# ScalarE normalises the rows in the first stage, with a shorter rank scan and another order of routing, scatters and keys at its end

## The edit

ScalarE writes the normalised rows `hs` (`f_norm`) and, for groups 4 to 7, `xh` (`x_norm`), as scale times x plus a bias; GpSimd computes the bias (minus mean times scale) beside the scale. The scan of the rank counts runs over the batches of its own call and one carried column instead of all 32 batches. The fifth group's routing (call 2) begins right after its logits, and other work of VectorE, the last slot update and the statistics of group 6 among it, follows it. GpSimd's powers stand at other places among the scatters, and PE and ScalarE do nearly all keys after the logits.

```diff
-        gs = sb("gs", [128, E, B])
+        counts = {n: (sb(f"chain{n}", [128, E, n + 1]), sb(f"gs{n}", [128, E, n + 1]), sb(f"gq{n}", [128, E, n + 1])) for n in (4, 8)}
...
+            def settle(ins):
+                own_pool[0] += 1
+                ins.then_inc(pool_own, 1)
+                pool.wait_ge(pool_own, own_pool[0])
+            def power(src, dst, rows, n, s_src, mid, s_dst, eps):
                 pool.wait_ge(A[s_src], n)
-                pool.tensor_tensor(mid[0:rows, :], src, eps[0:rows, :], ALU.add).then_inc(A[s_mid], 1)
-                pool.wait_ge(A[s_mid], n)
+                settle(pool.tensor_tensor(mid[0:rows, :], src, eps[0:rows, :], ALU.add))
                 pool.tensor_tensor(dst[0:rows, :], mid[0:rows, :], minus_half[0:rows, :], ALU.pow).then_inc(A[s_dst], 1)
...
             def x_power(g):
-                power(mvx[g % 2][:, :, 1], lrx[g % 2], 128, g + 1, "x_mv", "x_pw", lpx[g % 2], "x_rr", eps_ln)
+                power(mvx[g % 2][:, :, 1], lrx[g % 2], 128, g + 1, "x_mv", lpx[g % 2], "x_rr", eps_ln)
             def x_norm(g):
                 v = g % 2
                 pool.wait_ge(A["x_rr"], g + 1)
-                pool.tensor_tensor(msx[v][:, :], lrx[v][:, :], lrx[v][:, :], ALU.mult).then_inc(A["x_sq"], 1)
-                pool.wait_ge(A["x_sq"], g + 1)
-                pool.tensor_tensor(msx[v][:, :], msx[v][:, :], mvx[v][:, :, 1], ALU.mult).then_inc(A["x_ms"], 1)
-                pool.wait_ge(A["x_ms"], g + 1)
-                pool.tensor_tensor(msx[v][:, :], msx[v][:, :], eps_rms[:, :], ALU.add).then_inc(A["x_ep"], 1)
-                pool.wait_ge(A["x_ep"], g + 1)
+                settle(pool.tensor_tensor(msx[v][:, :], lrx[v][:, :], lrx[v][:, :], ALU.mult))
+                settle(pool.tensor_tensor(msx[v][:, :], msx[v][:, :], mvx[v][:, :, 1], ALU.mult))
+                settle(pool.tensor_tensor(msx[v][:, :], msx[v][:, :], eps_rms[:, :], ALU.add))
                 pool.tensor_tensor(rsx[v][:, :], msx[v][:, :], minus_half[:, :], ALU.pow).then_inc(A["x_rs"], 1)
...
             def f_power(g):
-                power(mvf[g % 2][:, :, 1], lrf[g % 2], 128, g + 1, "f_mv", "f_pw", lpf[g % 2], "f_rr", eps_ln)
+                v = g % 2
+                pool.wait_ge(A["f_mv"], g + 1)
+                pool.tensor_tensor(lpf[v][:, :], mvf[v][:, :, 1], eps_ln[:, :], ALU.add)
+                settle(pool.tensor_scalar(ngf[v][:, :], mvf[v][:, :, 0], -1.0, None, ALU.mult))
+                if g >= 2:
+                    pool.wait_ge(A["f_ln"], g - 1)
+                settle(pool.tensor_tensor(lrf[v][:, :], lpf[v][:, :], minus_half[:, :], ALU.pow))
+                pool.tensor_tensor(nmf[v][:, :], ngf[v][:, :], lrf[v][:, :], ALU.mult).then_inc(A["f_rr"], 1)
+            def x_shift(g):
+                v = g % 2
+                settle(pool.tensor_scalar(ngx[v][:, :], mvx[v][:, :, 0], -1.0, None, ALU.mult))
+                pool.wait_ge(A["x_rr"], g + 1)
+                pool.tensor_tensor(nmx[v][:, :], ngx[v][:, :], lrx[v][:, :], ALU.mult).then_inc(A["x_nm"], 1)
...
                 if LANES <= n - 6 < 2 * LANES:
+                    pool.wait_ge(A["x_ln"], n - 7)
                     x_power(n - 6)
+                    x_shift(n - 6)
                     x_norm(n - 6)
...
             scatter(1, 0, 14, 16)
             f_power(4)
-            scatter(1, 1, 8, 12)
+            scatter(1, 1, 8, 16)
             f_power(5)
-            scatter(1, 1, 12, 16)
+            scatter(2, 0, 16, 19)
             f_power(6)
-            scatter(2, 0, 16, 19)
+            scatter(2, 0, 19, 20)
+            scatter(2, 1, 16, 18)
             f_power(7)
-            scatter(2, 0, 19, 20)
-            scatter(2, 1, 16, 20)
+            scatter(2, 1, 18, 20)
...
+            def f_norm(g):
+                act.wait_ge(A["f_rr"], g + 1)
+                for b in range(G):
+                    last = act.activation(hs[:, g * G + b, :], xs[:, g * G + b, :], ACT.Identity, scale=lrf[g % 2][:, b:b + 1],
+                                          bias=nmf[g % 2][:, b:b + 1])
+                last.then_inc(A["f_ln"], 1)
+            def x_norm(g):
+                act.wait_ge(A["x_nm"], g - LANES + 1)
+                act.wait_ge(A["x_T"], g - 1)
+                act.wait_ge(A["sn"], g - 1 if g < LANES + 2 else 2 * LANES + g - 1)
+                for b in range(G):
+                    last = act.activation(xh[g % 2][:, b, :], xs[:, g * G + b, :], ACT.Identity, scale=lrx[g % 2][:, b:b + 1],
+                                          bias=nmx[g % 2][:, b:b + 1])
+                last.then_inc(A["x_ln"], 1)
...
+                if LANES <= n - 7 < 2 * LANES:
+                    x_norm(n - 7)
+                if live(n - LANES) and turn_of(n - LANES) == ITERS - 1:
+                    f_norm(group_of(n - LANES))
...
             sums_T(22)
+            f_norm(4)
+            f_keepT(4, upper(0))
             reset_gate(22)
             update_gate(22)
             candidate(22)
-            f_keepT(4, upper(0))
             sums_T(23)
             reset_gate(23)
+            router_exp(2, *CALLS[2])
             update_gate(23)
-            router_exp(2, *CALLS[2])
+            f_norm(5)
+            f_keepT(5, upper(1))
             candidate(23)
-            f_keepT(5, upper(1))
+            router_exp(3, *CALLS[3])
+            f_norm(6)
+            f_keepT(6, upper(2))
+            f_norm(7)
+            f_keepT(7, upper(3))
+            router_exp(4, *CALLS[4])
             act.wait_ge(A["s"], VISITS)
-            keys_out(0)
-            keys_out(1)
-            router_exp(3, *CALLS[3])
-            f_keepT(6, upper(2))
-            f_keepT(7, upper(3))
-            keys_out(2)
-            keys_out(3)
-            router_exp(4, *CALLS[4])
-            for u in range(4, len(units)):
+            for u in range(len(units)):
                 keys_out(u)
...
             sums(23)
+            f_turn2(4, upper(0))
             gates(22)
-            f_turn2(4, upper(0))
+            f_logits(4, upper(0))
             f_turn(21)
             sums_back(23)
-            f_logits(4, upper(0))
             gates(23)
             f_turn(22)
             f_turn2(5, upper(1))
+            ranks(2, bank[1])
             f_logits(5, upper(1))
-            ranks(2, bank[1])
             f_turn(23)
+            f_turn2(6, upper(2))
+            ranks(3, bank[3])
+            f_logits(6, upper(2))
+            f_turn2(7, upper(3))
+            f_logits(7, upper(3))
             keys(0)
             keys(1)
-            f_turn2(6, upper(2))
-            f_logits(6, upper(2))
-            ranks(3, bank[3])
-            f_turn2(7, upper(3))
-            f_logits(7, upper(3))
-            keys(2)
-            keys(3)
             ranks(4, bank[1])
-            for u in range(4, len(units)):
+            for u in range(2, len(units)):
                 keys(u)
...
             def x_stats(g):
+                if g >= 2:
+                    dve.wait_ge(A["x_rs"], g - 1)
                 stats(g, f"x_in{g}", 16, stx[g % 2], mvx[g % 2], "x_mv")
             def f_stats(g):
+                if g >= 2:
+                    dve.wait_ge(A["f_rr"], g - 1)
                 stats(g, "f_x", g + 1, stf[g % 2], mvf[g % 2], "f_mv")
...
-            def f_out(g):
-                dve.wait_ge(A["f_rr"], g + 1)
-                for b in range(G):
-                    last = dve.tensor_scalar(hs[:, g * G + b, :], xs[:, g * G + b, :], mvf[g % 2][:, b, 0:1], lrf[g % 2][:, b:b + 1],
-                                             ALU.subtract, ALU.mult)
-                last.then_inc(A["f_ln"], 1)
...
+                        ch, gs, gq = counts[n]
                         dve.tensor_tensor(ex(gmb), ex(gm[0]), ex(gv), ALU.add)
-                        step(dve.tensor_tensor(ex(gs), ex(gm[0]), ex(gv), ALU.add))
-                        step(dve.tensor_tensor_scan(flat(gp), flat(chain), flat(gs), 0.0, ALU.mult, ALU.add))
-                        dve.tensor_tensor(ex(gme), ex(gp), ex(gs), ALU.subtract).then_inc(f["pos"], 1)
+                        step(dve.tensor_tensor(gs[:, :, 1:n + 1], ex(gm[0]), ex(gv), ALU.add))
+                        step(dve.tensor_tensor_scan(flat(gq), flat(ch), flat(gs), 0.0, ALU.mult, ALU.add))
+                        dve.tensor_tensor(ex(gme), gq[:, :, 1:n + 1], gs[:, :, 1:n + 1], ALU.subtract).then_inc(f["pos"], 1)
+                        if c + 1 < len(CALLS):
+                            after = counts[CALLS[c + 1][1] - CALLS[c + 1][0]][1]
+                            dve.tensor_copy(after[:, :, 0:1], gq[:, :, n:n + 1])
...
-                if LANES <= n - 7 < 2 * LANES:
-                    x_out(n - 7)
-                if done is not None:
-                    f_out(group_of(done))
...
             values(23)
-            f_out(4)
             new_slots(21)
             updates(23)
             reset(22)
             new_input(22)
             f_add(21)
             f_keep_logits(4, upper(0))
+            r = routes[2]
```

(50 more changed lines are left out.)

## The computation

```python
# x: 32 x 128 x 128, ctx: 32 x 120 x 128, mask: 32 x 1 x 128 x 120
x = x + slot_attention(layernorm(x), ctx)   # 3 iterations: scores, softmax over the rows of x, updates, GRU cell
x = x + ffn_top2(layernorm(x))              # 8 experts, capacity 640 rows of all 4096, hidden 512
x = x + cross_attention(layernorm(x), ctx, mask)   # 16 heads of 8
x = x + ffn_top2_per_batch(layernorm(x))    # 8 experts, capacity 20 rows per batch, hidden 512

def layernorm(x): return (x - mean(x)) / sqrt(var(x) + 1e-5)

# routing of ffn_top2: softmax of x @ W_router.T + b, the two largest experts of a token;
# a token's row in its expert is the count of tokens before it that chose the same expert,
# and tokens past the capacity are dropped
```

## Baseline

| what | us |
|---|---|
| time, median of 3 (lowest, highest) | 807.77 (807.68, 809.83) |
| the profiled execution's own time | 808.31 |
| its span | 806.5 |
| PE busy | 705.3 (87%) |
| DVE busy | 503.3 (62%) |
| ACT busy | 402.5 (50%) |
| POOL busy | 409.7 (51%) |

### Profiler output for the unedited kernel

The page is one execution under the profiler, slowest core; times in us unless marked ns, Lnnn a source line. Parts: engine busy times, 40 slices in busy tenths (PEclk is TensorE's granted clock), DMA queues, the critical chain, the costliest instruction groups (busy, mean ns, idle before and its releaser), DMA issues.

```text
span 806.5 us, 15778 instructions
## 1 busy us (share of the span) xinstructions
PE 705.3 (87%) x5556; PEld 518.3 (64%) x5556; DVE 503.3 (62%) x1529; ACT 402.5 (50%) x1105; POOL 409.7 (51%) x566
## 2 busy tenths in 40 slices
PE   5899998899888766499956999999999995799998
PEld 3666566565555454288843677777777773678887
DVE  4666779879887883022215578777788876823322
ACT  3778765656665313133313566666666652222232
POOL 6412123311287466800015677777777534699930
PEclk9999999999999857699985999999999997689999
DMA  9200500000011000225411111100000000214544
GB/s 196 52 13 25 195 1 1 0 2 1 5 41 39 23 20 7 60 74 146 117 50 33 27 27 28 29 20 17 12 13 12 6 2 1 78 55 122 133 104 110
DMA packets 58474, 38.21 MB, mean 47 GB/s; under 512 B 9194, under 2 KB 53924, under 8 KB 58404
## 3 DMA queue, kind: packets, MB, share of 16 engines
q1 hardware_dynamic: 52996, 31.60, 14.6%
q0 software_dynamic: 4096, 5.28, 2.4%
q10 hardware_dynamic: 1312, 0.43, 0.3%
HBM read 26.25 MB, written 14.16 MB: 50 GB/s over the span
## 4 chain that ended last, share of the span: by engine, by line
PE 63%; DVE 18%; ACT 9%; issue 4%; POOL 3%; DMA 2%; ACTq 0%; POOLq 0%; DVEq 0%
PE ps L1220 9%; PE ps L1229 9%; PE ps L1291 5%; PE ps L1270 5%; PE ps L1274 4%; PE ps L1372 3%; ACT hT L727 3%; PE ps L1295 3%; DVE mxa L1845 2%; PE ps L1047 2%; PE ps L1032 2%; PE ps L1084 2%; PE ps L1426 2%; POOL rows L505 1%; PE ps L1067 1%
## 5 line engine op out<-in xcount | busy, mean ns | idle before, releaser
L594 POOL DMA_INDIRECT yg<-res,slot_i x64 | 67.7, 1057 | 91.8 <-DMA res<-ye 75.5
L1845 DVE TENSOR_REDUCE mxa<-ps 128x8 f32<-128x960 f32 x64 | 73.7, 1152 | 43.1 <-PE ps L1274 42.9
L890 ACT ACTIVATE pT<-ps 120x1024 f32<-120x1024 f32 x64 | 65.5, 1023 | 68.1 <-PE ps L1295 68.1
L1229 PEld LDWEIGHTS ps<-w,hT 128*128 128x128 f32 x640 | 76.5, 192 | 5.1
L505 POOL DMA_INDIRECT rows<-hs,slot_i x64 | 66.1, 1033 | 22.2 <-issue 17.8
L1270 PE MATMUL ps<-kb,qT 32*128 32x480 f32 x256 | 72.3, 640 | 4.9 <-DVE mxa L1845 4.6
L1229 PE MATMUL ps<-w,hT 128*128 128x128 f32 x640 | 76.6, 275 | 0.0
L1291 PE MATMUL ps<-qT,kb 32*120 32x128 f32 x1024 | 73.6, 282 | 0.8 <-ACT nmr L907 0.8
L1291 PEld LDWEIGHTS ps<-qT,kb 32*120 32x120 f32 x1024 | 61.0, 180 | 9.1 <-ACT nmr L907 8.6
L611 POOL TENSOR_SCALAR nmh<-mk 128x480 bf16<-128x480 int32 x32 | 58.6, 1830 | 2.4
L1823 DVE TENSOR_SCALAR hT<-ps 128x320 f32<-128x320 f32 x32 | 15.7, 492 | 62.1 <-PE ps L1220 62.1
(11 more groups left out here) (270 smaller groups left out, 1838.0 us busy)
## 6 DMA issues: line engine op xcount, KB each, us to landing
res<-ye SPq DMA_DIRECT2D x16, 320.0 KB, 2.9
w<-in_L_ffn_W_dram SPq DMA_DIRECT2D x16, 256.0 KB, 3.7
c_s<-in_ctx_dram SPq DMA_DIRECT2D x12, 240.0 KB, 3.3
rows<-ye SPq DMA_DIRECT2D x8, 320.0 KB, 4.4
rowbuf<-rows SPq DMA_DIRECT2D x8, 320.0 KB, 3.9
yb<-res SPq DMA_DIRECT2D x8, 320.0 KB
xs<-in_x_dram SPq DMA_DIRECT2D x8, 256.0 KB, 7.1
w<-L_ffn_experts_inter_dram SPq DMA_DIRECT2D x8, 256.0 KB, 3.4
```

The source lines that it names most:

```text
L594: pool.indirect_dma_start(out=yg[v][:, k, :], out_offset=None, in_=res_d[0], in_offset=bass.IndirectOffsetOnAxis(ap=slot_i[:, k, b:b + 1], ...
L890: act.activation(pT[b % 2][0:M, 2 * half:2 * half + 2, :], ps[0:M, 2:4, :], ACT.Exp).then_inc(C["p"], 1)
L1229: last = pe.matmul(bank[6 + r // 4][:, (r % 4) * D:(r % 4 + 1) * D], hT[s][:, c, r * 128:(r + 1) * 128], w2[s][:, c, :], start=(c == 0 and ...
L1845: dve.tensor_reduce(mxa[b % 2][:, 8 * half:8 * half + 8].rearrange("p (g j) -> p g j", g=2), ps[:, 0:2, 0:HG * M].rearrange("p g (j m) -> ...
```

## Timing with the edit

The edit hardly moved the run time (-0.46%).

The kernel with the change takes 804.39 us, median of 20 executions (800.86 to 807.42), against 808.14 us (805.78 to 810.51) for the kernel before on the same chips. The ratio is 0.9954, with a 95% interval of 0.9941 to 0.9967: 3.7 us faster, outside the forecast range and about a third of the forecast gain.

What follows compares the result with a forecast made beforehand. The prediction held that no engine bounds alone, with VectorE nearly full in the late waves and the fifth group's routing releasing the scatters. Waves 4 us plus end 6.5 us gave 10.5 us: 797.3 us, range 791.5 to 803.5.

Steps and rivals of the forecast that it cites:

- Eight normalisations leave five periods of the waves: Late waves of the first stage: moving eight normalisations off VectorE shortens five consecutive periods by about 1 us each, counted 4 us.
- ScalarE has the room: Late waves: ScalarE, busy 7.99 us of a 13.00 us stretch, can take the normalisations of 1.11 us each.
- GpSimd's extra small operations run beside: Waves: the small operations added on GpSimd run beside the other work; no cost was counted for them.
- The fifth group's slots come 6.5 us earlier within the end: End of the first stage: normalisations 2.2, slot update 2.1, statistics 1.2 and logits wait 1 leave the path, 6.5 us.
- a wait of 1.62 us: Before the fifth group's slots: most of the wait for its logits goes, counted as 1 us of the 6.5.
- the order on PE: End of the first stage: moving the second transpose ahead of the gates costs about 0.5 us.
- One more power in the queue and a vanished gap of 2.12 us cancel: Scatter queue from the fifth group on: one more GpSimd power costs 2 us, the 2.12 us gap goes; net nothing.
- A shorter scan adds a little: End of the first stage: the shorter scan adds a little to the 6.5 us, with no size given.
- the fifth group's slots set the start of the queue: After the last wave: the fifth group's routing on VectorE releases GpSimd's queue of 32 row scatters; experts start when it ends.
- the keys fit behind the scatters: End of the first stage: the keys still fit behind the scatters; no size given.
- The rival: Waves: ScalarE waits for GpSimd's powers, eight normalisations each add 1.1 us, end gives 6: 811 us; chance of slower 0.06.

## Review

### Why the prediction was wrong

**The main cause.** The kernel gained 3.7 us where 10.5 were forecast. Between two traces whose spans differ by 3.6 us, 3.5 stand in the first stage, in three small parts. Counted from the first slot update to the last scatter, the stage grew by 1.58 us with the long scan put back alone, by 1.36 with the whole end of the stage in its old order and its normalisations on VectorE, and by 1.15 with only the waves' normalisations back on VectorE. Together they make 4.1, against 3.25 measured. Some 0.4 us of the difference is a cost that GpSimd's new operations brought into the waves, told below; the rest, 0.4 us, stands in the queue of scatters, where the parts undone alone account for a loss of 1.65 us and the change lost 2.06. The gain is small because the time that VectorE was relieved of was mostly not on the path: it turned into waits of VectorE for PE and ScalarE, and 2.06 us were given back in the queue of scatters.

This split rests on marks in one trace of each kernel. The times of the same three kernels gave back more, 3.8, 2.2 and 3.3 us by their ratios, each uncertain by 1.5 to 1.7; their sum exceeds the whole gain, so the times confirm neither the sizes nor their order.

**Eight normalisations leave five periods of the waves, which fall by about 1 us each, 4 us.** Wrong, and the largest miss in proportion. One hand-cut window (13.00 us long, VectorE busy 12.33) was taken for a period and its 1 us given to nearly all five. PE's transposes of the normalised rows of groups 0 to 3, one in each of four consecutive periods, show their lengths: before 12.66, 11.70 and 10.24 us apart, after 11.72, 11.73 and 10.18. Only the first distance had anything to give, 0.94 us. Up to the first of these transposes it takes 94.63 us from the first slot update after the change and 94.67 with the normalisations back on VectorE, so the move gave nothing there. In the second distance the normalisations were off the path before the change too: the transpose of normalised rows at 164.38 us has no idle time ahead of it, and what PE waited for was VectorE's slot update, at an earlier transpose (kernel before):

```profile
162.11 0.66 PE L1005 MATMUL ps<-ident,sT 128*128 128x128 f32 x4 [1.24 <-DVE sT L1575]
```

The first scatter came 0.93 us earlier in all, and with the normalisations back on VectorE it came 1.0 us later. A busy share of 95% was no sign of what one more or one less operation is worth.

**"ScalarE has the room."** It had, but not where the normalisations were put. The distance of 11.7 us was then ScalarE's: its two normalisations, `xh` and `hs`, end its period and stand on the chain of waits right ahead of PE's transpose at 150.76 us (kernel after; start, us, what):

```profile
147.54 1.64 ACT xh L758 x4
149.17 1.55 ACT hs L749 x4
```

The move put onto ScalarE's tail what it took off VectorE's. With xh normalised earlier in ScalarE's period the distance fell to 11.4 us, where a chain through VectorE's values and slot update held it, so there was no more than 0.3 us behind this either.

**"GpSimd's extra small operations run beside."** Once they did not. In the second wave VectorE waits for a power of GpSimd (`rs`), which the bias operations now precede; before the change it did not wait there (kernel after):

```profile
120.55 0.69 DVE L1598 TENSOR_TENSOR tokn<-ps,rs 128x512 f32<-128x512 f32 x1 [0.97 <-POOL rs L455]
```

Against the first slot update the power ends 1.04 us later than before, about half of it because it starts later and half because it took 1.54 us in place of 1.01, and the next slot update comes 0.34 us later (79.48 against 79.14). Every kernel that keeps the bias operations has this wait of 0.97 us, also the one with the waves' normalisations on VectorE. No kernel leaves them out alone, so this cause is read from the traces and not tested.

**The fifth group's slots come 6.5 us earlier within the end.** They came 4.38 us earlier against the first scatter, and 0.57 of that is the scan's, which the sum left uncounted. The removal of the last slot update, the second normalisation and a statistics call from before the slots worked: from the fifth group's logits to its first scatter it took 17.1 us before (270.42 to 287.54) and takes 12.9 after (267.98 to 280.87). What failed is the part ahead of the logits, where a normalisation of 1.1 us and 1 us of a wait of 1.62 us were counted as gain. From VectorE's addition for visit 21 (`qn`, at 261.05 us before and 258.44 after) to the logits of the fifth group it took 9.37 us before and takes 9.54 after. VectorE's waits from 257 to 270.5 us before and from 255 to 268 us after, a little more than this stretch (engine, line waited for: us in total, times, longest), before and then after:

```profile
DVE lg L1496 <- PE ps L1018: 1.6, 1, 1.6
DVE qn L1564 <- PE ps L1088: 1.2, 1, 1.2
```

```profile
DVE qn L1605 <- PE ps L1134: 2.5, 2, 1.2
DVE qn L1583 <- ACT hT L785: 1.7, 2, 1.1
DVE xs L1532 <- PE ps L1051: 0.5, 1, 0.5
```

2.8 us of waits became 4.7. The normalisation left VectorE, and PE now waits 0.80 us for ScalarE's normalised rows and transposes them before the gates that VectorE needs. With the gates put ahead of that transpose again, the wait for the logits returned with 1.58 us and the slots came 0.2 us earlier. So the mis-sized step is not the order on PE, which the prediction charged with 0.5 us, but the reading of a wait as time that can be had: behind it stood a chain through PE and ScalarE of the same length.

**One more power in the queue and a vanished gap of 2.12 us cancel.** Wrong by 2.06 us. The powers of groups 6 and 7 both stand among the fifth group's scatters, each adding 2.05 us (from the end of one scatter, 284.51, to the next, 286.86, less the usual 0.30), where one stood before and added 1.6. The gap shrank only to 1.56 us. Its expected cause, keys ahead of the exponential, was gone (VectorE had waited 2.69 us for it before), but group 7's power waited behind scatters while its statistics were ready at 287.1 us. ScalarE waited 2.66 us for this power, and VectorE idled for the logits:

```profile
291.06 1.08 POOL L529 TENSOR_TENSOR lrf<-lpf,minus_half 128x4 f32<-128x4 f32 x1
```

```profile
297.88 0.19 DVE L1537 TENSOR_TENSOR lg<-ps,br 128x32 f32<-128x32 f32 x1 [4.80 <-PE ps L1064]
```

With this power placed two scatters earlier the gap was 0.30 us and the queue 1.29 us shorter.

**"A shorter scan adds a little."** It was the largest single part by the marks, 1.58 us: five scans of 0.69 us became 0.24 or 0.31, 2.0 us in all, and most of it came through. The Trainium skill, "DVE: opcode table, instruction layouts, handler registers and perf-mode slots", section 6, says that the built-in scan runs at half throughput. The trace agrees: 256 elements take 0.69 us, as long as a scalar_tensor_tensor of 512.

**Right.** The direction; that the fifth group's slots set the start of the queue; that the keys fit behind the scatters: the experts' first transpose follows the last scatter by 5.1 us, by 5.4 before. The rival, in which every one of eight normalisations lengthens its period while ScalarE waits for GpSimd's powers (811 us), did not come.

### What to carry to other kernels

Measure a period between two instances of the same instruction, and look at which of them has an idle time ahead and from whom; an engine that is 95% busy in a hand-cut window may have nothing to give. Before counting a wait as gain, follow the chain of the engine waited for: relieving one engine of an operation that another takes over at its tail moves the wait. In an in-order queue of long transfers, a small operation that another engine's chain hangs on belongs close to where its inputs are ready; here moving one up by two scatters shortened the queue by 1.29 us.

### What was not expected of the hardware

The granted clock falls to its lower level (1.2 GHz) for short stretches, and the traces of nearly the same programs have these at different places. Windows (start:end, length, busy us and (instructions) of PE, PEld, DVE, ACT, POOL, then the granted clock) of the kernel after, and of the one with xh normalised earlier in ScalarE's period (0.61 is a mean over the window):

```profile
200.00:203.40 3.40, 2.76 (x21) 2.32 (x20) 2.97 (x11) 1.74 (x7) 0.00 (x0) 1.00 0.00 0
```

```profile
200.00:203.40 3.40, 2.91 (x13) 2.83 (x14) 3.20 (x12) 0.62 (x3) 0.00 (x0) 0.61 0.00 0
```

In both, PE had been busy for 13 of the 14 us ahead (13.02 and 12.87), so its work until then does not tell why the clock fell in one and not in the other. In the second kernel the next slot update follows its predecessor after 10.66 us in place of 8.98 and the first scatter moves back by 1.6 us; the kernel with the gates ahead of group 4's transpose shows the same (10.57 us). In the last stage's first matmuls the kernel after was unlucky in turn, with a granted clock of 0.55 over 7 us where the kernel before had 0.73 over 6 (chain of waits, before and then after):

```profile
708.26 4.94 PE ps L1220 x12
```

```profile
703.37 6.40 PE ps L1264 x12
```

These 1.5 us account for what the kernel after lost behind the experts' start: up to them both take 372.1 us from there. That they are chance and not the change's is likely, not shown, with one trace of each. The Trainium skill, "TensorE: Matmul & The Clock Gate", Part 1, says that one kernel shows different numbers of cold matmuls (those at the lower clock) from run to run. The traces here, one each of kernels that differ in a few instructions, fit that and cannot show it. Such stretches are as large as the parts of this change, which is why differences of 1 to 2 us are read here from marks inside one stage and not from the times.
